# Building the adjacency matrices from one-hots of the source's low 7 bits and of a combined key, with fp32 weights

### What does this kernel compute?

```python
# edges: src, dst sorted by dst; edge_type_2 in {0, 1}; edge_weight in [0, 1)
neigh = segment_sum(h1[src], dst)                      # layer 0, every edge
msg = where(edge_type == 0, msgs[0], msgs[1])          # layer 1, twice: by type
agg = segment_sum(msg, row); agg + x @ root + bias     # w = einsum('rb,bio->rio', att, basis), 30 bases of 512x512, twice
agg = segment_sum(h[src], dst)                         # layer 2, five times, every edge
out = segment_sum(support[src] * edge_vals[:, None])   # layer 3, weighted
```

### What was edited?

A window's result now has the source's low 7 bits on the partitions. Two keys per edge carry the rest: (destination, type, source's high bits), 384 values in a window, for the two typed matrices, and (destination, source's high bits), 192 values, for the weighted one, with the fp32 weight as its value. A tile takes two matmuls: 384 columns in f16 (the weights are the upper halves of the fp32 one-hot, read as bf16) and 192 in fp32. VectorE writes three one-hots a tile, GpSimd adds nothing any more, ScalarE evicts twice a window, and the matrix of all edges is the sum of the two types, added by VectorE once per 128 destinations. STEP is 3 instead of 4, the ring of windows in PSUM 3 instead of 2. The loops over windows are unrolled; one step still loops. The keys are shifted every four windows, so that they compare with the same 1536 numbers.

```diff
-STEP = 4
+STEP = 3
 MOST = -(-ET // STEP)
-NPART = 6
+TW = W * 2 * NT
+AWW = W * NT
+REL = 4
+RING = 3
...
-        wrem = lay(2 * EC, F32, "p (a t) -> p a t", a=2)
-        vals = lay(EC * NPART, BF16, "p (t v) -> p t v", v=NPART)
-        iota_s = lay(N, F16)
-        onehot_s = lay(STEP * N, F16, "p (k s) -> p k s", k=STEP)
-        onehot_d = lay(STEP * NPART * W, BF16, "p (k v w) -> p k v w", k=STEP, v=NPART)
+        krel = lay(2 * 2 * EC, F32, "p (b a t) -> p b a t", b=2, a=2)
+        iota_s = lay(REL * TW, F16)
+        onehot_s = lay(STEP * P, F32, "p (k s) -> p k s", k=STEP)
+        onehot_s16 = onehot_s.rearrange("p k s -> p (k s)").bitcast(BF16).rearrange("p (k s h) -> p k h s", k=STEP, h=2)[:, :, 1, :]
+        onehot_t = lay(STEP * TW, F16, "p (k c) -> p k c", k=STEP)
+        onehot_w = lay(STEP * AWW, F32, "p (k c) -> p k c", k=STEP)
...
-        wparts = rest[:, 0:2 * NT * 3 * W].rearrange("p (k j c) -> p k j c", k=2, j=NT)
-        wsum = rest[:, 2 * NT * 3 * W:2 * NT * 4 * W].rearrange("p (k j c) -> p k j c", k=2, j=NT)
-        aw_row = rest[:, 2 * NT * 4 * W:2 * NT * 4 * W + N]
+        aw_row = rest[:, 0:N]
+        erow_d = rest[:, N:N + 256]
...
+        BLOCKS = N // P
+        PER = P // W
+        CH = 2 * 32
...
-        win = [psum[:, 3 * b:3 * b + 3, :].rearrange("p k c -> p (k c)").rearrange("p (j c) -> p j c", j=NT)
-               for b in range(2)]
+        def evicted(w):
+
+            return win_free[w % RING], w // RING + 2
+
+        def staged_again(s):
+
+            return lot_of[("turn", s - 2, 5)] + 1
+
+        def side_copied(n):
+
+            return n + 3
+        win = [psum[:, 2 * b:2 * b + 2, :] for b in range(RING)]
...
-            with pool.Fori(0, NB) as g:
-                for u in range(GB):
-                    b, s = u % 2, u // 8
-                    if u % 8 == 0:
-
-                        pool.wait_ge(side_ps, stage_free_at(g, s))
-                    pool.wait_ge(win_free[b], HB * g + u // 2 + 2)
-                    part = [wparts[:, b, :, W * v:W * v + W] for v in range(3)]
-                    pool.tensor_tensor(wsum[:, b, :, :], part[0], part[1], ALU.add).then_inc(wsum_ready[b], 1)
-                    pool.wait_ge(wsum_ready[b], HB * g + u // 2 + 1)
-                    pool.tensor_tensor(aw_stage[:, s % 2, :, W * (u % 8):W * (u % 8) + W],
-                                       wsum[:, b, :, :], part[2], ALU.add).then_inc(wparts_free[b], 1)
+            pool.wait_ge(keys_ready, 1)
+            for a in range(2):
+                x = pool.tensor_copy(krel[:, 0, a, :], ecol[:, 1 + a, :])
+            x.then_inc(krel_ready, 1)
...
+            pool.wait_ge(krel_ready, 1)
+            for a, by in ((0, REL * TW), (1, REL * AWW)):
+                x = pool.tensor_scalar(krel[:, 1, a, :], krel[:, 0, a, :], float(-by), None, ALU.add)
...
-            dve.tensor_copy(erow[0:ER, 0:3, :], erow_i[0:ER, 0:3, :]).then_inc(erow_ready, 1)
-            dve.wait_ge(erow_ready, 1)
-            dst2 = erow[0:ER, 1, :].rearrange("p (h e) -> p h e", h=2)
+            dve.tensor_scalar(erow_i[0:ER, 3, :], erow_i[0:ER, 0, :], P - 1, None, ALU.bitwise_and)
+            dve.tensor_copy(erow_d[0:ER, :], erow_i[0:ER, 1, :])
+            step(dve.tensor_scalar(erow_i[0:ER, 0, :], erow_i[0:ER, 0, :], 7, None, ALU.logical_shift_right))
+            dve.tensor_copy(erow[0:ER, 0, :], erow_i[0:ER, 3, :])
+            dve.tensor_scalar(erow[0:ER, 1, :], erow_i[0:ER, 2, :], 0.0, float(NT), ALU.not_equal, ALU.mult)
+            step(dve.tensor_copy(erow[0:ER, 2, :], erow_i[0:ER, 0, :]))
+            step(dve.tensor_tensor(erow[0:ER, 1, :], erow[0:ER, 1, :], erow[0:ER, 2, :], ALU.add))
+            dve.scalar_tensor_tensor(erow[0:ER, 1, :], erow_d[0:ER, :], float(2 * NT), erow[0:ER, 1, :], ALU.mult, ALU.add)
+            dve.scalar_tensor_tensor(erow[0:ER, 2, :], erow_d[0:ER, :], float(NT), erow[0:ER, 2, :], ALU.mult, ALU.add).then_inc(erow_ready, 1)
+            dst2 = erow_d[0:ER, :].rearrange("p (h e) -> p h e", h=2)
...
-            dve.memset(vals[:, :, 0:1], 1.0)
-            dve.tensor_scalar(vals[:, 0:EC, 1], ecol[:, 2, :], 0.0, None, ALU.is_equal)
-            dve.tensor_scalar(vals[:, 0:EC, 2], ecol[:, 2, :], 0.0, None, ALU.not_equal)
-            step(dve.tensor_copy(vals[:, 0:EC, 3], ecol[:, 3, :]))
-            step(dve.tensor_tensor(wrem[:, 0, :], ecol[:, 3, :], vals[:, 0:EC, 3], ALU.subtract))
...
-            with dve.Fori(0, NB) as g:
-                following = window(g * GB)
-                for u in range(GB):
-                    w = g * GB + u
-                    first, steps, before = unpack(following)
-                    if u + 1 < GB:
-                        following = window(w + 1)
-                    with dve.Fori(0, steps) as q:
-                        for k in range(STEP):
-                            t = nc.s_assert_within(first + STEP * q + k, 0, EC - 1, skip_runtime_bounds_check_because="a window's steps end less than a step past its last tile")
-                            dve.wait_ge(onehot_free[k], before + q + 1)
-                            dve.tensor_scalar(onehot_s[:, k, :], iota_s, ecol[:, 0, bass.ds(t, 1)], None, ALU.is_equal)
-                            dve.scalar_tensor_tensor(
-                                onehot_d[:, k, :, :], iota_s[:, bass.ds(w * W, W)].unsqueeze(1).broadcast_to([P, NPART, W]),
-                                ecol[:, 1, bass.ds(t, 1)], vals[:, bass.ds(t, 1), :].rearrange("p o v -> p (o v)").unsqueeze(2).broadcast_to([P, NPART, W]),
-                                ALU.is_equal, ALU.mult).then_inc(onehot_ready[k], 1)
+                return dve.value_load(wrow_i[0:1, 0, w:w + 1], min_val=0, max_val=PACKED)
+
+            def sum_types(s):
+
+                for k in range(RING):
+                    dve.wait_ge(*evicted(PER * s + PER - 1 - k))
+                dve.tensor_tensor(adj[:, 0, :, P * s:P * s + P], typed[:, s % 2, 0, :, :], typed[:, s % 2, 1, :, :], ALU.add).then_inc(typed_summed, 1)
+
+            following = window(0)
+            for w in range(NW):
+                first, steps, before = unpack(following)
+                if w + 1 < NW:
+                    following = window(w + 1)
+                n, u = w // REL, w % REL
+                if u == 0:
+                    dve.wait_ge(krel_ready, n + 1)
+                with dve.Fori(0, steps) as q:
+                    for k in range(STEP):
+                        t = nc.s_assert_within(first + STEP * q + k, 0, EC - 1, skip_runtime_bounds_check_because="a window's steps end less than a step past its last tile")
+                        dve.wait_ge(onehot_free[k], before + q + 1)
+                        dve.tensor_scalar(onehot_s[:, k, :], iota_s[:, 0:P], ecol[:, 0, bass.ds(t, 1)], None, ALU.is_equal)
+                        dve.tensor_scalar(onehot_t[:, k, :], iota_s[:, TW * u:TW * u + TW], krel[:, n % 2, 0, bass.ds(t, 1)], None, ALU.is_equal)
+                        dve.tensor_scalar(onehot_w[:, k, :], iota_s[:, AWW * u:AWW * u + AWW], krel[:, n % 2, 1, bass.ds(t, 1)],
+                                          ecol[:, 3, bass.ds(t, 1)], ALU.is_equal, ALU.mult).then_inc(onehot_ready[k], 1)
+                if w >= PER and w % PER == RING:
+                    sum_types(w // PER - 1)
+            sum_types(BLOCKS - 1)
...
-            with act.Fori(0, NB) as g:
-                following = act.value_load(wrow_i[0:1, 2, bass.ds(g * GB, 1)], min_val=1, max_val=NW * MOST)
-                for u in range(GB):
-                    w = g * GB + u
-                    b, s = u % 2, u // 8
-                    through = following
-                    if u + 1 < GB:
-                        following = act.value_load(wrow_i[0:1, 2, bass.ds(w + 1, 1)], min_val=1, max_val=NW * MOST)
-                    act.wait_ge(onehot_free[STEP - 1], through + 1)
-                    act.activation(adj[:, 0, :, bass.ds(w * W, W)], win[b][:, :, 0:W], ACT.Copy)
-                    if u % 8 == 0:
-                        act.wait_ge(side_ps, stage_free_at(g, s))
-                    act.activation(typed[:, s % 2, :, :, W * (u % 8):W * (u % 8) + W].rearrange("p m j d -> p j m d"),
-                                   win[b][:, :, W:3 * W].rearrange("p j (m d) -> p j m d", m=2), ACT.Copy)
-                    act.wait_ge(wparts_free[b], HB * g + u // 2 + 1)
-                    act.activation(wparts[:, b, :, :], win[b][:, :, 3 * W:6 * W], ACT.Copy).then_inc(win_free[b], 1)
-                    for lot in by_window[u]:
-                        side_lot(g, *lot)
+                        act.wait_ge(side_out, side_copied(n))
+                        act.dma_start(aw_dram[:, a, :], aw_row).then_inc(row_out, 16)
+
+            def move_keys(n):
+
+                act.wait_ge(krel_ready, n)
+                for a, by in ((0, REL * TW), (1, REL * AWW)):
+                    x = act.activation(krel[:, n % 2, a, :], krel[:, (n - 1) % 2, a, :], ACT.Copy, bias=float(-by))
```

(170 more changed lines are left out.)

10 lines of the change are left out of this document (removed).

### What did one profiled run look like?

How to read it: one execution, slowest core, us unless ns; L and a number is a source line. 1 busy time by engine, 2 the same in 40 slices (tenths; PEclk the granted TensorE clock), 3 DMA queues, 4 the chain that set the end, 5 groups by cost and what they waited for, 6 DMA issues and landing times.

```text
span 2142.8 us, 32809 instructions
## 1 busy us (share of the span) xinstructions
PE 1952.1 (91%) x11716; PEld 996.0 (46%) x11729; DVE 903.6 (42%) x1780; ACT 668.2 (31%) x1256; POOL 164.2 (8%) x215
## 2 busy tenths in 40 slices
PE   4878787867999998999999999999999999987998
PEld 3656565654433343444444444444444444433443
DVE  6969696952421116210011222245353535386022
ACT  1545444442466604211111100023232323265100
POOL 2424242420000000000000000000000000000000
PEclk9999998987999996999999999999999999998999
DMA  4868686858010005210000110250000000011011
GB/s 104 195 159 197 158 195 153 191 166 301 1 35 0 1 1 172 93 40 1 1 20 1 39 40 31 91 252 6 20 1 25 1 25 1 15 54 64 10 51 48
DMA packets 47436, 158.30 MB, mean 74 GB/s; under 512 B 9316, under 2 KB 11260, under 8 KB 38816
## 3 DMA queue, kind: packets, MB, share of 16 engines
q1 hardware_dynamic: 42880, 142.28, 23.2%
q10 hardware_dynamic: 4384, 13.78, 1.8%
HBM read 120.38 MB, written 35.65 MB: 73 GB/s over the span
## 4 chain that ended last, share of the span: by engine, by line
PE 78%; DVE 7%; issue 5%; DVEq 4%; ACT 3%; DMA 1%; another core or an unknown queue 1%; POOL 0%; ACTq 0%; POOLq 0%
PE psum L1195 28%; PE psum L1181 27%; PE psum L1413 6%; PE psum L1129 5%; PE psum L1264 2%; PE psum L1317 2%; DVE hs L589 2%; PE psum L1095 2%; DVE hs L588 2%; PE psum L1364 2%; DVEq L588 1%; ACT adj L882 1%; DVEq L589 1%; DVEq L575 1%
## 5 line engine op out<-in xcount | busy, mean ns | idle before, releaser
L1195 PE MATMUL psum<-hs,adj 128*128 128x512 f16 x2880 | 643.1, 380 | 0.8 <-DVE hs L693 0.8
L1181 PE MATMUL psum<-wb,xt 128*128 128x512 f32 x1152 | 508.3, 599 | 15.5 <-DVE hs L821 13.4
L1195 PEld LDWEIGHTS psum<-hs,adj 128*128 128x128 f16 x2880 | 280.1, 98 | 354.0 <-issue 37.3
L1181 PEld LDWEIGHTS psum<-wb,xt 128*128 128x128 f32 x1152 | 218.2, 192 | 283.7 <-issue 281.6
L588 DVE TENSOR_SCALAR hs<-hs 128x1536 f16<-128x1536 f16 x384 | 241.2, 628 | 80.1 <-PE psum L1129 48.5
L1129 PE MATMUL psum<-hs 128*128 128x96 bf16 x4608 | 233.8, 210 | 22.2 <-DVE hs L589 18.3
L1129 PEld LDWEIGHTS psum<-hs 128*128 128x128 f16 x4608 | 209.4, 100 | 37.3 <-DVE hs L589 26.9
L589 DVE SCALAR_TENSOR_TENSOR hs<-hs 128x96 bf16 x384 | 166.5, 434 | 0.0
L967 ACT ACTIVATE adj<-hs,pbias 128x512 f32<-128x512 f32 x216 | 134.5, 707 | 86.1 <-PE psum L1264 86.1
L1000 ACT ACTIVATE ua<-ua 128x512 f32<-128x512 f32 x60 | 37.9, 631 | 335.3 <-DVE ua L835 187.6
L772 DVE TENSOR_TENSOR vt<-psum,adj 128x512 f32<-128x512 f32 x24 | 16.6, 692 | 271.9 <-PE psum L1181 271.9
(11 more groups left out here) (211 smaller groups left out, 1599.5 us busy)
## 6 DMA issues: line engine op xcount, KB each, us to landing
hs<-in_L_gnn_basis SPq DMA_DIRECT2D x64, 960.0 KB, 7.6
aw_scratch<-xt ACTq DMA_DIRECT2D x12, 768.0 KB, 4.4
adj<-aw_scratch SPq DMA_DIRECT2D x1, 9216.0 KB, 38.1
x_scratch<-adj SPq DMA_DIRECT2D x24, 256.0 KB, 2.1
hs<-x_scratch SPq DMA_DIRECT2D x24, 256.0 KB, 2.6
ts_scratch<-adj SPq DMA_DIRECT2D x1, 4608.0 KB, 17.9
as_scratch<-adj SPq DMA_DIRECT2D x1, 4608.0 KB, 29.3
adj<-ts_scratch SPq DMA_DIRECT2D x1, 4608.0 KB, 13.9
```

Source lines behind the costliest of these rows:

```text
L1181: x = pe.matmul(psum[:, bank, :], xt[:, i, k, :], w[:, k, :], start=first and k == 0, stop=last and k == 3)
L1195: x = pe.matmul(psum[:, i % 2 + (4 * half if own else 0), :], adj[:, m, j, P * i:P * i + P], hs[:, t, half, j, :], start=n == 1 or (own an ...
```

### How fast was the old version?

| what | value |
|---|---|
| time, median of 3 runs | 2145.6 us (2144.73 to 2150.99) |
| the profiled execution, its own time | 2144.63 us |
| its span | 2142.8 us |
| TensorE busy | 1952.1 us (91%) |
| VectorE busy | 903.6 us (42%) |
| ScalarE busy | 668.2 us (31%) |
| GpSimd busy | 164.2 us (8%) |
| mean granted TensorE clock | 0.962 |

### What did the forecast say?

VectorE was to hold the build stage, the DMA engines close behind: 265 us of tiles plus 75 of window starts, 340 us, so the stage falls from 430 to about 350 and 2145.6 - 80 = 2066 us, range 2030 to 2105.

### What happened to the run time?

Faster: a run takes 3.6% less time than it did.

The kernel after takes 2071.94 us (2064.25 to 2073.98) beside 2148.3 us for the kernel before, a ratio of 0.9639 with a 95% interval of 0.9608 to 0.967: 76 us faster, and it comes from the build stage. The next stage begins with the first transposition of x, L1144.

A forecast was written before the change was run, and what follows sets the result against it.

The forecast's parts named there:

- the sum: Build stage: VectorE's 265 us for tiles plus 75 for window starts, 340 us; stage falls from 430 to about 350.
- window starts: VectorE, build stage: each window's start costs 0.78 us (3.82 less 4 x 0.76), 75 us in all, kept after the change.
- the forecast 80 us: Build stage: falls from 430 to about 350 us, what follows stays, so 2145.6 - 80 = 2066 us.
- The step that a window takes three tiles, not four: Build stage: some 272 edges a window, perhaps one in seven needing a second step; about 330 tiles instead of 384.
- The step that VectorE holds the stage, before and after: Build stage: before, VectorE busy 350.9 us and TensorE 347.4, little room; after, VectorE's 340 us hold about 350.
- close behind: Build stage after: the DMA engines, about 310 us of basis loads that stay, come close behind VectorE.
- The costs of a tile: Build stage: VectorE 0.8 us a tile, no cheaper; TensorE 0.57 us (0.4 fp32, 0.17 f16), 190 us instead of 234.
- The way to the other side: TensorE, build stage: fp32 matmul and weight load do not overlap, 1.1 us a tile, kernel 2190 us; chance of slower 0.06.

### Why was the prediction right in its time and wrong in its reasons?

The kernel was forecast at 2066 us and took 2071.9, with a stage 80 us shorter where 77.5 were measured. The time was met by luck: what the sum counted on was worth little, and what brought the time it did not have.

**The main cause of the outcome.** The change unrolled the loop over windows, which used to run as four laps of 24. With this alone in the kernel before, it took 2102.8 us instead of 2148.1: 45 of the 76 us. A lap of 24 windows took some 110 us where 24 windows of 4.11 us make 98.6, so each of three turns cost 11 to 12 us: the last block's six lots of transpositions stood in a row, TensorE paused 4.79 us at the jump, VectorE stood still for 9.54 (4.46 to 5.02 and 9.28 to 9.54 over the three), and the matmuls after it ran at the lower clock (3.84 us for a window's 48 instead of 2.28). The prediction read the stage as one stretch of 430 us with mean busy times, and gave no term to the unrolling. Its views of the stage were too coarse to show the turns. Its own terms show how much went unexplained: in the kernel before, 384 tiles of 0.76 us and 96 window starts of 0.78 us are 367 us, and the stage took 430. Fewer tiles account for 27 of the forecast 80 us (367 less 340); the rest is this gap of 63 us, most of which the forecast left to GpSimd, whose additions lengthen the masked one-hot (0.13 us in the mean over 384 tiles, 51 us). Cutting those additions gave 11 us, and the three turns are some 35 of the 63.

**The step that a window takes three tiles, not four.** It was the saving that the forecast named on VectorE. The count was nearly right: 330 tiles forecast, 318 visited. Its worth was not. STEP = 3 alone in the kernel before saved 21 us, on top of the single lap 12 us, and the kernel after with STEP = 4 took 2070.1 us, the same as with 3. STEP also sets the number of one-hot slots, so these runs weigh the tiles and the slot together. A count of work on an engine is worth time only while that engine holds the stage.

**The step that VectorE holds the stage, before and after.** Before, GpSimd's additions stretched its masked one-hot to 434 ns in the mean; cutting them to a twelfth gave back 46 us of busy time and 11 us of the kernel's. Between the turns VectorE was near the limit, busy 82 of 92 us, and TensorE 78; over the whole stage neither held it alone. After, VectorE is busy 245 us of 354, not 340 of 350, and idles 105.7 us before its first comparison. What holds the kernel after are the loads of the bases: with half of each load left out it took 2043.7 us, 28 less. The prediction had the DMA engines "close behind", at 310 us of work for a stage of 350; it took the stage to be longer than they need, and in the event they were what was left to wait for, at a share of 0.85. Whether their rate or the two buffers, each reloaded only after its matmuls, sets that limit was not tried: halving the bytes eases both. Around four of the longest loads on the chain of waits (from 79, 135, 169 and 222 us, each for some 10 us) the DMA share is 0.92 to 0.96, which speaks for the rate there.

**The costs of a tile.** VectorE's was forecast at 0.8 us and is 0.72 us from one to the next; TensorE's at 0.57 us and it is 0.49 us, by the start of one tile to the next in a run of three. Both terms were a little too high. So on VectorE the new form bought next to nothing per tile beside one that GpSimd left alone, as forecast (0.76 to 0.72 us); in the mean, GpSimd's part included, a tile's busy time fell from 0.91 to 0.77 us. For TensorE a tile took 0.61 us before. The lighter form, the shorter evictions and the silent GpSimd share the 19 us between the kernel with one lap and three tiles (2091.0 us) and the kernel after.

**The way to the other side**, by which the fp32 matmul and its weight load do not overlap, a tile costs 1.1 us and the kernel ends at 2190 us, did not come: the weight loads run beside the matmuls, and a tile takes 0.49 us.

### What carries over to other kernels?

Before pricing the work inside a loop, cut its stage into short stretches and count instructions in each: here the places where few ran, at a lower clock, were the turns of an outer loop, and what one cost was the length of a lap less its windows at the pace between the turns. Then work out the time before by the terms of the forecast too: what they leave unexplained is not saved until something is shown to remove it. When a change lifts several limits at once, ask which engine or queue is next; here it was the loads, at a DMA share of 0.85, and beside them three tiles or four in a step made no difference. Busy time saved on an engine that idles for others comes back as idle time: with 46 us saved on the masked one-hot, VectorE's idle time rose by 37.

### What did the runs show of the hardware that was not expected?

- The turn of the outer loop paused VectorE for 9.54 us and TensorE for 4.79 us, with nothing in the profile that held them at the end: the one-hot slots were free from 128.66 us, 8.1 us before VectorE went on, and both PSUM windows from 130.06, before TensorE's pause began.
- VectorE's comparison of 128 columns with fp32 out took 282 ns, of 192 columns with a product 374 ns, and of 384 columns in f16 314 ns: the f16 result of 384 columns cost 32 ns more than the fp32 one of 128 and less than the fp32 one of 192. 1536 columns in f16 took 628 ns in the mean of the kernel before.
- After a wait of 1.76 us for a load TensorE ran at its lower clock level for three tiles, so that an f16 matmul of 384 columns took 0.48 to 0.53 us instead of 0.34. After a wait of 2.94 us it did not.
